# Gate network and MLP merged into one stage, with the gate's scalar made once per four chunks

**Trace summary.** One profiled execution on the slowest core, in us unless ns is written; L12 is line 12 of the kernel. 1 busy time (PEld: TensorE's weight loads), 2 busy tenths in 40 slices (PEclk: granted clock), 3 DMA queues, 4 the chain that ended last, 5 costly groups with the idle time before them and its releaser, 6 DMA issues. The chain is left out here.

```text
span 1118.4 us, 19872 instructions
## 1 busy us (share of the span) xinstructions
PE 954.7 (85%) x6747; PEld 495.0 (44%) x6747; DVE 669.1 (60%) x1334; ACT 598.1 (53%) x1271; POOL 372.5 (33%) x858
## 2 busy tenths in 40 slices
PE   0274489999999999998499957959899899998997
PEld 0152133333333333332133345747677666665664
DVE  8853779999999999992333483161544333332354
ACT  1365068888888888888355524422554433332222
POOL 3433224434443443443433621540460000002731
PEclk9896579999999999999699978976999999998999
DMA  8156812112112111000630000007010011111111
GB/s 208 19 153 210 261 45 61 44 49 56 44 49 54 45 45 52 22 14 19 183 76 0 1 1 1 1 1 255 31 45 1 18 31 42 42 44 33 52 49 35
DMA packets 83218, 66.90 MB, mean 60 GB/s; under 512 B 27312, under 2 KB 61744, under 8 KB 83120
## 3 DMA queue, kind: packets, MB, share of 16 engines
q1 hardware_dynamic: 75936, 58.81, 18.8%
q0 software_dynamic: 2048, 4.20, 1.2%
q10 hardware_dynamic: 5136, 2.62, 0.8%
HBM read 38.07 MB, written 27.53 MB: 59 GB/s over the span
## 5 line engine op out<-in xcount | busy, mean ns | idle before, releaser
L561 DVE TENSOR_REDUCE nmax<-ps 128x2 f32<-128x1024 f32 (+3 forms) x384 | 351.3, 952 | 38.3 <-PE ps L623 28.2
L598 ACT ACTIVATE probs<-ps 128x512 f32<-128x512 f32 (+3 forms) x768 | 316.2, 501 | 92.7 <-PE ps L635 92.3
L635 PE MATMUL ps<-q,k 51*128 51x512 bf16 (+3 forms) x768 | 203.9, 332 | 7.7 <-DMA q<-shift_dram 3.7
L615 PE MATMUL ps<-k,q 48*128 48x512 bf16 (+3 forms) x768 | 169.2, 342 | 23.9 <-POOL shift L519 14.0
L652 PE MATMUL ps<-probs,v_all 128*18 128x512 f32 (+3 forms) x1536 | 175.9, 494 | 0.3 <-POOL probs L548 0.3
L635 PEld LDWEIGHTS ps<-q,k 51*128 51x128 bf16 x768 | 64.2, 93 | 186.4 <-ACT probs L598 175.7
L547 POOL TENSOR_TENSOR idle<-zero 128x1 f32<-128x1 f32 x256 | 49.6, 194 | 221.6 <-ACT probs L598 221.1
L548 POOL TENSOR_SCALAR_AFFINE_SELECT probs<-probs 128x256 f32<-128x256 f32 x256 | 104.3, 407 | 0.0
L1441 POOL DMA_INDIRECT yr<-sorted_y,place x32 | 30.7, 961 | 201.5 <-POOLq L1318 192.0
L623 PE MATMUL ps<-mask,ident 64*128 64x64 bf16 (+1 forms) x1024 | 86.1, 208 | 0.0
L1351 PE MATMUL ps<-W,b_xT 128*128 x160 | 78.0, 611 | 0.0
(11 more groups left out here) (233 smaller groups left out, 1552.1 us busy)
## 6 DMA issues: line engine op xcount, KB each, us to landing
split<-part SPq DMA_DIRECT2D x48, 256.0 KB, 3.8
q<-split SPq DMA_DIRECT2D x64, 96.0 KB, 2.5
k<-split SPq DMA_DIRECT2D x64, 96.0 KB, 2.5
W<-in_L_ffn_W_dram SPq DMA_DIRECT2D x24, 256.0 KB, 5.6
o<-ev SPq DMA_DIRECT2D x128, 36.0 KB
sorted_x<-empty ACTq DMA_DIRECT2D x1, 2560.0 KB, 11.7
xb<-sorted_x SPq DMA_DIRECT2D x40, 64.0 KB, 1.9
sorted_y<-b_y SPq DMA_DIRECT2D x40, 64.0 KB, 1.5
```

Source lines behind the costliest of these rows:

```text
L561: v.tensor_reduce(out, k.ps[:, 2 * (n % 2):2 * (n % 2) + 2, 0:w], AX.X, ALU.max, negate=True).then_inc(maxed, 1)
L598: act.activation(probs[:, e % RING, 0:w], k.ps[:, 4 + e % 3, 0:w], ACT.Exp, scale=float(HD) ** -0.5).then_inc(exped, 1)
L615: mm = pe.matmul(out[h][:, 0:w], Q[p % SLOTS][rows, t * P:(t + 1) * P], K[p % SLOTS][rows, c0:c0 + w], start=True, stop=True)
L635: pe.matmul(k.ps[:, 4 + (2 * n + h) % 3, 0:w], K[p % SLOTS][rows, t * P:(t + 1) * P], Q[p % SLOTS][rows, q0:q0 + w], start=True, stop=True ...
```

**Old kernel.**

- time, median of 3 runs: 1120.9 us (1119.98 to 1124.02)
- profiled execution: 1120.39 us
- its span: 1118.4 us
- busy, TensorE matmul: 954.7 us (85%)
- busy, VectorE: 669.1 us (60%)
- busy, ScalarE: 598.1 us (53%)
- busy, GpSimd: 372.5 us (33%)

**Reference program.**

```python
def _L0_ffn_ref(x, ...):                       # the gate network, 3 cycles
    gf = _global_net(x.mean(axis=1, keepdims=True), ...)
    out = x
    for _ in range(NUM_CYCLES):
        tf = _coupling_net(out, ...)           # 128 -> 128 -> 64 -> 32 -> 1, gelu between, sigmoid last
        combined = 0.7 * gf + 0.3 * tf
        coupling = BASE_COUPLING + adaptive_range * (combined - 0.5) * 2.0
        out = out + coupling * _twist(out)     # _twist: [p_r, -p_i, -o_r, o_i] of [o_r, o_i, p_r, p_i]
    return out
def _block(hs, ...):                           # after the attention
    o = _student_linear(o, *cp)
    hs = hs + o
    h2 = _layernorm(hs, ln2_g, ln2_b)
    m = _student_linear(_gelu_new(_student_linear(h2, *cf)), *cm)
    return hs + m
x = x + s * _silu(g)                           # s from _block, g from the gate network
xn = _layernorm(x, axis=-1)
```

**Modification.** The two stages become one, with one program for each engine. The permutation matmul goes: each twist is now two products of 64 partitions on VectorE, the upper half of one operand against the other half of xnT. The fourth layer is one matmul per group with w4 on a block diagonal, one tanh and one scaling per group; four matmuls with a matrix of signs, each from 32 partitions, spread the four rows over all partitions. Projection, residual add and moments of the MLP run between the groups, a batch at a time. SiLU is made in the MLP loop from a tanh instead of a sigmoid, and the last products of a chunk go from GpSimd to VectorE. The eight adds that begin hs move to GpSimd's program at the start of the attention.

```diff
                     pool.tensor_tensor(part[2], nrest[i][:, :, :], part[1], ALU.subtract).then_inc(split, 1)
 
+                for c in range(NC):
+                    at = slice(4 * c, 4 * c + 4)
+                    pool.tensor_tensor(k.hs[:, at, :], k.xn[:, at, :],
+                                       k.bias_rows[:, P:2 * P].unsqueeze(1).broadcast_to([P, 4, D]), ALU.add)\
+                        .then_inc(begun, 1)
                 parts(0)
...
+                pool.memset(w4d[:, :], 0.0).then_inc(zeroed, 1)
+                pool.memset(sel[:, :], 0.0).then_inc(signs, 1)
+                pool.wait_ge(signs, 1)
+                for i in range(4):
+                    pool.memset(sel[32 * i:32 * i + 1, :], 1.0).then_inc(signs, 1)
+                pool.wait_ge(signs, 5)
+                for i in range(4):
+                    for at in (0, 96):
+                        pool.memset(sel[32 * i:32 * i + 1, at:at + 32], -1.0).then_inc(signs, 1)
...
+                join(0)
+                join(1)
+                for n in range(QUADS):
+                    for m in range(4 * n, 4 * n + 4):
+                        pool.wait_ge(moved, m + 1)
+                        pool.tensor_tensor(k.xnT[:, cols(m)], k.xnT[:, cols(m)], move[:, m % 4, :], ALU.add)\
+                            .then_inc(stepped, 1)
+                    if n < 2:
+                        join(n + 2)
...
+                def couple(n):
+                    v.wait_ge(th_out, n + 1)
+                    after(v, spread, 4 * (n - 1))
+                    v.tensor_scalar(cq[:, n % 2, :], th[:, n % 2, :], c1[:, 0:1], c0q[:, n % 2:n % 2 + 1], ALU.mult, ALU.add)\
                      .then_inc(coupled, 1)
-                    v.wait_ge(twisted, m + 1)
-                    v.wait_ge(coupled, m + 1)
-                    after(v, stepped, m - 1)
-                    v.tensor_tensor(move[:, m % 2, :], th[:, m % 2, :], k.ps[:, twist_bank(m), :], ALU.mult).then_inc(moved, 1)
-                v.wait_ge(in_over, 64)
-                for b in range(B):
+
+                def twist(m):
+                    v.wait_ge(spread, m + 1)
+                    after(v, stepped, m - 3)
+                    bank = k.ps[:, 6 + m % 2, :]
+                    v.tensor_tensor(move[0:64, m % 4, :], bank[64:128, :], k.xnT[64:128, cols(m)], ALU.mult)
+                    v.tensor_tensor(move[64:128, m % 4, :], bank[0:64, :], k.xnT[0:64, cols(m)], ALU.mult).then_inc(moved, 1)
+
+                def norm(b):
+                    v.wait_ge(joined, b + 1)
+                    v.wait_ge(in_over[b], 16)
+                    v.tensor_tensor(even[:, batch(b)], even[:, batch(b)], over[:, batch(b)], ALU.mult).then_inc(normed, 1)
+
+                def base(b):
                     for c in (2 * b, 2 * b + 1):
-                        v.wait_ge(sig_out, c + 1)
-                        v.tensor_tensor(silu[:, c, :], sig[:, c % 2, :], k.ps[:, c % 2, :], ALU.mult).then_inc(gated, 1)
-                    at = slice(b * S, (b + 1) * S)
-                    v.wait_ge(joined, b + 1)
-                    v.tensor_tensor(even[:, at], even[:, at], over[:, at], ALU.mult).then_inc(normed, 1)
-                v.wait_ge(normed, B)
+                        v.wait_ge(proj, c + 1)
+                        v.tensor_tensor(chunk(k.hs, c), chunk(k.hs, c), as_rows(k.ps[:, 4 + c % 2, :]), ALU.add)\
+                         .then_inc(based, 1)
+                    v.wait_ge(based, 2 * b + 2)
+                    moments(v, k.hs, w, s, range(8 * b, 8 * b + 8))
+
+                def even_out(c):
+                    v.wait_ge(s.rstd, 1)
+                    for t in tiles(c):
+                        v.tensor_scalar(rows[:, t, :], k.hs[:, t, :], w.mv[:, t, 0:1], w.rstd[:, t:t + 1],
+                                        ALU.subtract, ALU.mult).then_inc(s.out, 1)
+
+                for n in range(QUADS):
+                    couple(n)
+                    if n == QUADS - 1:
+                        v.wait_ge(s.std, 1)
+                        v.reciprocal(w.rstd[:, :], w.std[:, :]).then_inc(s.rstd, 1)
+                        even_out(0)
+                        even_out(1)
+                    for m in range(4 * n, 4 * n + 4):
+                        twist(m)
+                    for b in ((0, 1), (2,), (3,))[n] if n < 3 else ():
+                        norm(b)
+                    if 1 <= n < 5:
+                        base(n - 1)
+                even_out(2)
+                even_out(3)
+                for c in range(NC):
+                    v.wait_ge(half_out, c + 1)
+                    after(v, weighed, c - 1)
+                    v.scalar_tensor_tensor(out=silu[:, c % 2, :], in0=half_th[:, c % 2, :], scalar=1.0, in1=k.ps[:, 7, :],
+                                           op0=ALU.add, op1=ALU.mult).then_inc(gated, 1)
+                    if c + 4 < NC:
+                        even_out(c + 4)
+                    v.wait_ge(down, c + 1)
+                    v.wait_ge(biased, c + 1)
+                    v.tensor_tensor(chunk(k.hs, c), chunk(k.hs, c), as_rows(k.ps[:, 6, :]), ALU.add).then_inc(summed, 1)
+                    v.wait_ge(gated, c + 1)
+                    v.wait_ge(summed, c + 1)
+                    v.scalar_tensor_tensor(out=chunk(k.hs, c), in0=as_rows(silu[:, c % 2, :]), scalar=0.5,
+                                           in1=chunk(k.hs, c), op0=ALU.mult, op1=ALU.mult).then_inc(weighed, 1)
+                    v.wait_ge(weighed, c + 1)
+                    v.tensor_tensor(chunk(k.x, c), chunk(k.x, c), chunk(k.hs, c), ALU.add).then_inc(added, 1)
+                    v.wait_ge(added, c + 1)
+                    moments(v, k.x, wx, s3, tiles(c))
...
+                for n in range(1, QUADS + 1):
+                    last = n == QUADS
+                    if not last:
+                        first(n, (0, 1))
+                    third(n - 1)
+                    if not last:
+                        first(n, (2, 3))
+                    fourth(n - 1)
+                    if not last:
+                        second(2 * n)
+                        second(2 * n + 1)
+
+                act.wait_ge(s.mv, NT)
+                act.activation(w.std[:, :], w.mv[:, :, 1], ACT.Sqrt, bias=k.eps[:, 0:1]).then_inc(s.std, 1)
...
+                def half_tanh(c):
+                    act.wait_ge(turned_x, c + 1)
+                    after(act, gated, c - 1)
+                    act.activation(half_th[:, c % 2, :], k.ps[:, 7, :], ACT.Tanh, scale=0.5).then_inc(half_out, 1)
...
+                def fourth(n):
+                    pe.wait_ge(a3_out, n + 1)
+                    pe.matmul(k.ps[:, 3, :], w4d[:, :], a3[:, :], start=True, stop=True).then_inc(mm4, 1)
+
+                def fifth(n, which):
+                    pe.wait_ge(coupled, n + 1)
+                    for i in which:
+                        m, at = 4 * n + i, slice(32 * i, 32 * i + 32)
+                        after(pe, moved, m - 1)
+                        pe.matmul(k.ps[:, 6 + m % 2, :], sel[at, :], cq[at, n % 2, :], start=True, stop=True)\
+                          .then_inc(spread, 1)
+
+                def project(b):
+                    pe.wait_ge(normed, b + 1)
+                    for c in (2 * b, 2 * b + 1):
+                        after(pe, based, c - 1)
+                        for t in tiles(c):
+                            mm = pe.matmul(k.ps[:, 4 + c % 2, (t % 4) * P:(t % 4 + 1) * P], even[:, t * P:(t + 1) * P],
+                                           k.wT[:, W_CP:W_CP + P], start=True, stop=True)
+                        mm.then_inc(proj, 1)
+
+                first(0, (0, 1, 2, 3))
+                pe.wait_ge(small, 9)
+                pe.matmul(k.ps[0:64, 4, 0:B], u1[:, :], mean[:, :], start=True, stop=True).then_inc(gl_mm, 1)
+                second(0)
+                pe.wait_ge(gl_act, 1)
+                pe.matmul(k.ps[0:32, 4, 0:B], u2[:, :], g1[:, :], start=True, stop=True).then_inc(gl_mm, 1)
+                pe.wait_ge(gl_act, 2)
+                pe.matmul(k.ps[:, 4, 0:B], u3w[:, :], g2[:, :], start=True, stop=True).then_inc(gl_mm, 1)
+                second(1)
+                pe.wait_ge(signs, 13)
+                pe.wait_ge(gl_act, 3)
+                for n in range(1, QUADS):
+                    first(n, (0, 1))
+                    third(n - 1)
+                    first(n, (2, 3))
+                    fourth(n - 1)
+                    second(2 * n)
+                    fifth(n - 1, (0, 1))
+                    second(2 * n + 1)
+                    fifth(n - 1, (2, 3))
+                    if n >= 2:
+                        project(n - 2)
...
+                def turn_x(c):
+                    pe.wait_ge(stepped, 4 * QUADS - NC + c + 1)
+                    if c == 0:
+                        pe.wait_ge(moved, 4 * QUADS)
+                    after(pe, gated, c)
+                    for t in tiles(c):
```

(176 more changed lines are left out.)

218 lines of the change are left out of this document (30 added, 188 removed).

**Forecast.** It took TensorE to bound the gate's groups before, a spread and VectorE round trip after, and VectorE the stretch before the MLP. Terms 35 - 5 + 1 - 1 = 30 us gave 1091 us, range 1079 to 1103.

**After the run.** Run time went down by 3.2%.

The changed kernel takes 1083.1 us (median; the four times are 1082.1, 1083.1, 1083.2 and 1090.7) against 1120.4 us before on the same chip. The ratio is 0.9675, with a 95% interval of 0.9627 to 0.9724. The profiled executions have spans of 1118.4 and 1081.3 us, 37.1 us apart.

A forecast was written before the change was run, and what follows sets the result against it.

The forecast's parts named there:

- the main step: Between gate and MLP: 37 us set by VectorE go between the groups, a tail stays; the MLP's start comes 35 us earlier.
- The gate stays as long as before, though TensorE has less to do: Gate's six groups: a spread and VectorE round trip sets 15 us a group with a projection, 13 without; length unchanged.
- The start gives back 5 us: Gate stage's start: first matmuls no longer wait for VectorE's small writes, slowed by GpSimd's adds of hs; about 5 us.
- The MLP's first matmul at 642 us: Between gate and MLP: the first L934 comes at about 642 us instead of 676.6, 35 us earlier.
- The MLP loop grows by 5 us: MLP loop, bound by TensorE: it takes in the transposes of xnT, 5 of their 6.1 us.
- Its end is 1 us shorter: End of the MLP loop: 1 us shorter.
- The adds moved ahead of attention cost 1 us: Attention's start: 9.8 us of moved adds mostly hide behind the first row maxima and cost 1 us.
- The strongest rival: tanh and gelu need different tables (20 us), adds delay attention 10 us, groups stretch 1 us each: about 1127 us; slower: 0.02.

**Why the prediction was right, and where it missed.**

Forecast were 1091 us, with a range of 1079 to 1103; measured were 1083.1 us, 37 us faster. The direction and the main step held; several terms were mis-sized, the end of the stage most, and one effect was not foreseen.

**The main cause** is the stretch between the gate and the MLP in which VectorE set the pace and TensorE was half idle. Before, 34.6 us passed between the last twist and the MLP's first matmul. The change puts the scaling of the heads, the projection, the residual adds and the moments between the gate's groups, and SiLU and most of the normalising into the MLP loop. With the first four and the normalising of the first two chunks put back behind the groups, and all else as changed, the kernel took 1103.0 us instead of 1083.1: 20 us of the 37. For the rest there is only a comparison of traces, not a run of its own: it gives 11 us to what went into the MLP loop, together with the border between the two stages that is gone, and 6.5 us to the lighter gate and its earlier start.

**"The gate stays as long as before, though TensorE has less to do"**: right. From the stage's start to the last twist it took 100.8 us before and 98.0 us after, now with the other work inside. The forecast period of a group was 15 us with a projection and 13 without; with the clock full it was 14.0 us with one, and without one it would be some 12.2 by an estimate (13.85 us measured with a fall of the clock, less the 1.6 us that such a fall costs a group with one, 15.6 against 14.0). The 24 spreads, forecast at 12 to 23 us, took 22.1. The reason given, a round trip between the spreads and VectorE's two products per twist, was borne out: with one product per twist, which leaves out the exchange of the halves, the period was 12.46 us and the kernel took 1065.5 us. It is not the only limit, as TensorE's work stands in the same chain: with the fourth layer's matmul done four times over each group grew by the 2.6 us of the added matmuls, and the kernel took 1095.6 us, 12.5 us more.

**"The start gives back 5 us"**: right for the reason given, and there was more. With the small network ahead of the first layer again, as before, the first matmul came 1.7 us after the stage's start instead of 6.8: 5.0 us for the writes of VectorE that no longer hold it up. These writes also got smaller, and no run parts that from the adds that went from GpSimd. The changed order, first layer ahead of the small network, gave another 2.9 to 3.6 us to the first spread, which the forecast did not count.

**"The MLP's first matmul at 642 us"**: the trace has 641.5 us, but by two misses that cancel. The stage started 3.8 us later than before, which can't be put down to the moved adds: with the adds of hs taken out of the attention's start again it started at 545.6 us, and in other runs with them there anywhere from 541.0 to 546.1. Measured from the stage's start the gain was 39.0 us, 4 more than the 35 forecast.

**"The MLP loop grows by 5 us"**: 3.2 us. The transposes of xnT cost 4.8 us in it, as forecast, where they took 6.1 us before at a granted clock of 0.57 to 0.75. Why the loop grew by less than they cost is not shown.

**"Its end is 1 us shorter"**: this term failed; it was 6.7 us. I had counted VectorE's work and not ScalarE's queue. Before, ScalarE had a square root that waits for the last moments ahead of its copies of the turned tiles, and VectorE took those moments only after normalising 24 tiles; the copies began at 751.6 us, 13 us after the last down matmul. Now the moments come first, and the copies run beside the normalising. With the old order put back this stretch took 18.1 us instead of 13.5. The other 2 us are the 24 normalisings, 6.24 us instead of 8.31; GpSimd, which has less to do there now, may be why, but no run tests that. The whole time of that run, 1084.0 us, was the same as with the new order, so that the shorter stretch is shown and its worth in the time is not. The stages behind took 1.5 us longer than before, 361.3 us, but in the traces of all changed kernels they took 357.4 to 361.9 us.

**"The adds moved ahead of attention cost 1 us"**: no cost can be seen. They ran from 119.0 to 128.8 us, and GpSimd then waited 2.5 us more for the row maxima; with the adds put back into the gate stage the kernel took 1087.3 us and not less.

**Not foreseen: TensorE's clock within the groups.** Before, TensorE was busy 9.4 to 10.0 of 10 us there, with hardly a wait, and its granted clock stayed at 1.00 from 560 to 640 us. Now it waits 0.2 to 1.4 us several times in a group, and behind such waits the granted clock falls from 1.00 (2.4 GHz) to 0.50 (1.2 GHz) in some groups and not in others. One group of the changed kernel in windows of 1 us, the granted clock in the eighth column:

```profile
580.00:581.00 1.00, 0.44 (x3) 0.29 (x2) 0.97 (x2) 0.69 (x1) 0.42 (x1) 1.00 0.00 0
581.00:582.00 1.00, 0.76 (x3) 0.02 (x1) 0.95 (x3) 0.00 (x0) 0.85 (x1) 1.00 0.08 16
...
584.00:585.00 1.00, 1.00 (x6) 1.00 (x6) 0.95 (x3) 0.00 (x0) 0.84 (x2) 0.50 0.00 0
585.00:586.00 1.00, 1.00 (x6) 1.00 (x6) 1.00 (x2) 0.00 (x0) 1.00 (x1) 0.50 0.00 0
586.00:587.00 1.00, 1.00 (x4) 0.48 (x3) 1.00 (x3) 0.00 (x0) 1.00 (x1) 0.50 0.00 0
587.00:588.00 1.00, 1.00 (x4) 0.38 (x2) 0.97 (x5) 0.37 (x1) 1.00 (x2) 0.97 0.00 0
```

This group took 15.6 us, the next one, without such a fall, 14.0; groups of the same code in the traces of two variants, with falls of about 7 us, took 17.3. The Trainium skill, page "TensorE: Matmul & The Clock Gate", section "A second HAM failure mode: psum-queue depth-cycling", tells of another kernel, in bf16, in which short idle times between groups of matmuls let the clock swing between its two levels. The traces here, in fp32, agree: the clock swings between 1.00 and 0.50, and one and the same group takes 14.0, 15.6 or 17.3 us. This costs the change part of its gain, and it differs from run to run: four groups in a row took 59.1 us in the trace of the changed kernel and 65.7 us in that of the kernel with the last moments put late, whose profiled execution took 1095.2 us, its others 1082.6 to 1088.3.

**The strongest rival** asked that tanh and the MLP's gelu take different tables, with sixteen loads of 1.28 us. It fell: in the trace of the changed kernel there is one load at 637.9 us, ahead of the MLP's first gelu, and none at the eight tanh between the gelus. The Trainium skill, page "ScalarE: Activation LUTs", section "Table sets: the hidden batching unit", has it that functions come in sets, tanh in more than one, and that only a change of set costs a load; the trace agrees with the 8 tanh that came without one.

**What to carry to other kernels.**

Look for a stretch between two stages in which one engine sets the pace and the others are half idle, and for a stage whose limit is another engine: the work of the first fits into the second as long as its own chain is not lengthened, and here that was 20 us of 37. Make room first: every us of matmul in the groups counted, and so did the products that a later matmul waits for. Read the in-order queues at a stage's end: one square root that waits for the last data held up all copies behind it, for 4.7 us of this stretch.

**What the runs showed of the hardware that was not expected.**

A VectorE product over 64 partitions takes as long as over 128 (693 and 688 ns for 512 columns), also when it reads one half of the partitions and writes the other; splitting a twist in two doubles its price. In groups where TensorE waited 0.2 to 1.4 us several times, its granted clock fell to half for 3 to 7 us in some and not at all in others: the same group took 14.0, 15.6 or 17.3 us. In the groups of the kernel before, where TensorE hardly waited, it did not happen, nor in those with one product per twist between 560 and 610 us. Two spreads from different row tiles, issued back to back, took 1.13 us together, as long as one alone (1.12 us); those with a wait in between gained nothing from that, and the 24 cost 22.1 us in all.
